# The order of two tanh halves and a sigmoid on ScalarE in a recurrent step

**Trace summary.** The page is one execution under the profiler, slowest core; times in us unless marked ns, Lnnn a source line. Parts: engine busy times, 40 slices in busy tenths (PEclk is TensorE's granted clock), DMA queues, the critical chain, the costliest instruction groups (busy, mean ns, idle before and its releaser), DMA issues.

```text
span 1810.5 us, 96765 instructions
## 1 busy us (share of the span) xinstructions
PE 1678.8 (93%) x40057; PEld 1371.3 (76%) x40057; DVE 1128.8 (62%) x8425; ACT 807.6 (45%) x5624; POOL 11.5 (1%) x12
## 2 busy tenths in 40 slices
PE   2588799999999999999999999999999999999898
PEld 1467687787778778787878778787887878787776
DVE  8566565756666565666756566665756666575541
ACT  1244444444444444444444444444444444444342
POOL 2000000000000000000000000000000000000000
PEclk9776699999999999999999999999999999999788
DMA  4000000000000000000000000000000000000000
GB/s 192 6 4 9 3 4 9 4 12 4 12 4 3 12 4 12 4 12 4 3 13 3 12 3 12 4 4 12 3 12 4 13 3 4 9 7 3 6 4 7
DMA packets 9560, 20.76 MB, mean 11 GB/s; under 512 B 1536, under 2 KB 7712, under 8 KB 8864
## 3 DMA queue, kind: packets, MB, share of 16 engines
q1 hardware_dynamic: 9120, 14.58, 2.3%
HBM read 12.48 MB, written 2.10 MB: 8 GB/s over the span
## 4 chain that ended last, share of the span: by engine, by line
PE 90%; DVE 5%; ACT 3%; issue 2%; DMA 0%; SPq 0%; DVEq 0%
PE gates L334 59%; PE turn_b L398 8%; PE mm_b L389 4%; PE mm_c L309 3%; PE mm_a L389 2%; PE mm_a L290 2%; PE turn_a L389 2%; PE mm_b L290 2%; DVE h L833 2%; ACT so L612 2%; PE mm_c L290 1%; PE mm_b L390 1%; PE mm_a L323 1%; PE mm_b L323 1%; PE mm_c L323 1%
## 5 line engine op out<-in xcount | busy, mean ns | idle before, releaser
L334 PEld LDWEIGHTS gates<-h,wr_h 128*128 128x128 f16 x36864 | 996.3, 96 | 335.7 <-DVE h L833 312.7
L334 PE MATMUL gates<-h,wr_h 128*128 128x32 f16 x36864 | 1097.7, 177 | 74.9 <-DVE h L833 55.5
L608 ACT ACTIVATE fold<-gates 128x6 f32<-128x6 f32 x2048 | 285.3, 178 | 774.2 <-PE gates L334 774.2
L824 DVE TENSOR_TENSOR_SCAN cells<-fold 128x10 f32<-128x10 f32 x2048 | 285.8, 179 | 432.2 <-ACT fold L608 425.6
L833 DVE SCALAR_TENSOR_TENSOR h<-so,tc 128x2 f16<-128x2 f32 x2048 | 259.9, 161 | 187.9 <-ACT tc L616 162.5
L616 ACT ACTIVATE tc<-cells 128x2 f32<-128x2 f32 x2048 | 297.0, 196 | 0.0
L612 ACT ACTIVATE so<-gates 128x4 f32<-128x4 f32 x1024 | 178.4, 174 | 126.0
L398 PE MATMUL turn_b<-w_s,hid 128*128 128x256 f32 x512 | 175.4, 429 | 0.0
L837 DVE COPY fold<-cells 128x4 f32<-128x4 f32 x1024 | 169.4, 165 | 0.0
L840 DVE TENSOR_TENSOR h<-hist,h 128x4 f16<-128x4 f32 x1024 | 166.3, 162 | 3.3 <-issue 3.3
L835 DVE SCALAR_TENSOR_TENSOR hist<-so,tc 128x4 f32<-128x4 f32 x1024 | 163.4, 160 | 0.0
(11 more groups left out here) (144 smaller groups left out, 1012.6 us busy)
## 6 DMA issues: line engine op xcount, KB each, us to landing
w_s<-in_w SPq DMA_DIRECT2D x2, 2048.0 KB, 13.9
xt_s<-in_xt SPq DMA_DIRECT2D x16, 128.0 KB, 2.7
x_s<-in_x SPq DMA_DIRECT2D x16, 128.0 KB, 2.1
out<-y_s SPq DMA_DIRECT2D x16, 128.0 KB, 2.0
wq_s<-in_w_gu SPq DMA_DIRECT2D x3, 384.0 KB, 5.1
wr_s<-in_wr SPq DMA_DIRECT2D x1, 768.0 KB, 7.2
wk_s<-in_wk SPq DMA_DIRECT2D x1, 768.0 KB, 9.1
wq_s<-in_w_down SPq DMA_DIRECT2D x2, 352.0 KB, 7.6
```

The costliest lines, as they stand in the source:

```text
L334: return pe.matmul(sums[:, :, lane * B:(lane + 1) * B], wr_h[:, w, k, g * D + m * P:g * D + (m + 1) * P], h16[:, s % 2, piece, k].unsqueez ...
L608: act.activation(fold[:, m * B:(m + 1) * B].rearrange("p b i q -> p b (i q)")[:, :, 4:7], gates[:, m, col:col + 3 * B].rearrange("p (q b) ...
L824: v.tensor_tensor_scan(cells[:, m * B:(m + 1) * B].rearrange("p b i -> p (b i)"), half[:, :, 0], half[:, :, 1], 0.0, ALU.subtract, ALU.mul ...
```

**Old kernel.**

- time, median of 3 runs: 1807.51 us (1806.41 to 1809.02)
- the profiled execution: 1812.43 us, span 1810.5 us
- PE busy: 1678.8 us, 93%
- DVE busy: 1128.8 us, 62%
- ACT busy: 807.6 us, 45%
- mean granted clock of TensorE: 0.957 of full speed
- fold (L608, ACT): 2048 x 178 ns
- scan (L824, DVE): 2048 x 179 ns
- so (L612, ACT): 1024 x 174 ns
- tc (L616, ACT): 2048 x 196 ns
- h (L833, DVE): 2048 x 161 ns

**Computes.**

```python
x_proj = jnp.einsum('bli,ig->blg', x, Wk)

def step(carry, xp_t):
    c, h = carry
    gates = xp_t + h @ Wr
    f, o, g = jnp.split(gates, 3, axis=-1)
    sf = jax.nn.sigmoid(f)
    c_new = c * sf + (1.0 - sf) * jnp.tanh(g)
    h_new = jax.nn.sigmoid(o) * jnp.tanh(c_new)
    return ((c_new, h_new), h_new)

_, hs = jax.lax.scan(step, (c0, h0), jnp.swapaxes(x_proj, 0, 1))
```

**Change tried.** The first half's tanh moves ahead of o's sigmoid, which now stands between the two halves. The first product of h waits for the sigmoid, which is behind the first tanh on the same engine; the second product waits for the second tanh. `tc_ready` is raised once in a step instead of twice. The operations and their sizes stay.

```diff
@@ ScalarE, gate_functions @@
+                act.wait_ge(c_ready, KD * st + 1)
+                act.activation(tc[:, 0], cells[:, :B, NODE - 1], ACT.Tanh)
                 act.wait_ge(o_done, st + 1)
                 act.activation(so[:].rearrange("p k b -> p (k b)"), gates[:, 2, col:col + W], ACT.Sigmoid,
                                scale=1.0 / GATE_SCALE).then_inc(o_ready, 1)
-                for m in range(KD):
-                    act.wait_ge(c_ready, KD * st + m + 1)
-                    act.activation(tc[:, m], cells[:, m * B:(m + 1) * B, NODE - 1], ACT.Tanh).then_inc(tc_ready, 1)
+                act.wait_ge(c_ready, KD * st + 2)
+                act.activation(tc[:, 1], cells[:, B:, NODE - 1], ACT.Tanh).then_inc(tc_ready, 1)
@@ VectorE, cell @@
                 for m in range(KD):
-                    v.wait_ge(tc_ready, KD * st + m + 1)
+
+                    v.wait_ge((o_ready, tc_ready)[m], st + 1)
                     v.scalar_tensor_tensor(nxt[:, HIGH, m], so[:, m], H_SCALE, tc[:, m], ALU.mult, ALU.mult).then_inc(hi_ready, 1)
```

**Estimate beforehand.** Bound: the chain of scan, ACT's tanh and sigmoid, first product h and next step's first gate matmul. With h 0.038 us later per step, 778 steps give 30 us, taken as 28: 1836 us, range 1815 to 1855.

**Effect.** Change in run time: +0.95%.

The changed kernel takes 1824.42 us (median of 4 runs, 1822.92 to 1825.85) against 1807.69 us (1806.41 to 1809.02): 16.7 us more, ratio 1.0095 with a 95% interval of 1.0083 to 1.0107. It is slower.

The account below looks back on a forecast made before the run.

Parts of the forecast that it names:

- The bound: Inside a recurrent step: one chain of scan, ACT's tanh and sigmoid, first product h, next step's first gate matmul.
- the steps that TensorE ends: The 246 steps where TensorE's own background matmuls end last, or nearly so; few of them were to lose anything.
- the hand-over from DVE to ACT: Scan's end to first tanh's start: 0.034 to 0.06 us, taken from neighbouring hand-overs because no row shows it.
- the tanh gains little on its old place: First tanh, moved ahead of o's sigmoid, was to start only 0.02 to 0.05 us earlier than before.
- The sigmoid behind a tanh: o's sigmoid starts 0.095 us after the first tanh's start, near 907.39 instead of 907.26, and ends 0.174 us later.
- The count of steps: PE waits for h in 778 of 1,024 steps; 0.038 us later in each makes 30 us, taken as 28.
- The strongest case for the other side: Sigmoid 0.07 us behind the tanh, tanh within 0.02 us of scan's end: h 0.01 us earlier, about 1798 us; faster 0.06.

**Why the prediction was right in direction, and too high in size within its range.**

**The main cause.** The changed kernel is 16.7 us slower because the first instruction of ACT's pair now waits for the later of the pair's two inputs. The pair of first tanh and o's sigmoid takes ACT the same in either order, 0.266 to 0.268 us from the first start to the last end (before: sigmoid from 0.189, tanh to 0.457; after: tanh from 0.213, sigmoid to 0.479, all counted from the scan's start). Before, the pair could start when o's gates were there, 0.189 us after the scan's start, and the sigmoid began in the shadow of the scan. Now it waits for the scan's result, at 0.213. So h comes at 0.511 us instead of 0.489, and the median step takes 1.642 us instead of 1.621; 703 of 1,024 steps grew by as much. Pairs of runs that had the same number of matmuls for o, fewer or more than 12, and so earlier or later gates in both orders, show this as cause. With four matmuls less for o the old order took 1755.1 us and the new one 1817.4, a gap of 62.3 us (some 5 of them from a lower granted clock in the second). With four more they took 1910.2 and 1852.3, and the new order won by 57.9 us.

**The bound was read rightly.** The prediction took the chain scan, ACT, first product of h, first gate matmul as the bound, with the steps that TensorE ends as the exception. After the change TensorE's loads wait for h 779 times, as before, and steps of 1.695 us with expert work behind the gates did not change.

**The mis-sized term is the hand-over from DVE to ACT.** The prediction had the tanh start 0.034 to 0.06 us behind the scan's end, from the neighbouring hand-overs, and its sum went by the middle, 0.047. The tanh starts 0.213 - 0.179 = 0.034 us behind it, at the low end and 0.013 us sooner than the sum had it. At the 737 steps that its 28 us stand for (28 / 0.038) this alone is 9.6 us of the 11.3 us by which the predicted increase was too high. That the tanh gains little on its old place was right.

**The sigmoid behind a tanh came out right by luck.** The prediction placed it 0.095 us after the tanh's start and gave it its old duration of 0.174 us, which ends 0.269 us after the tanh's start. It started 0.111 us after it and lasted only 0.155, so it ended 0.266 us after. The two errors nearly cancel, so this term was only 0.003 us off, but they show that a start-to-start interval from one place and a duration from another must not be mixed. From end to end the traces agree better: a sigmoid of this size ends 0.062 us after the tanh ahead of it in the changed kernel, and 0.063 after it where one was put between the two tanh, though its durations there are 0.155 and 0.165 us; behind an idle ACT it is 0.173 or 0.174. In these two kernels each tanh that overlaps the instruction ahead of it ends 0.092 or 0.093 us after it. In total h came 0.022 us later instead of 0.038: 0.013 of the miss is the hand-over from DVE to ACT and 0.003 the pair. The steps grew by 0.021.

The Trainium skill, page "ScalarE: Activation LUTs", section "What ACT_TABLE_LOAD costs", says that ACTIVATEs back to back overlap by about 93 ns. The changed kernel agrees: 0.417 - 0.324 = 93 ns from the tanh to the sigmoid, and 102 ns from the sigmoid to the second tanh.

**The count of steps was nearly right.** The prediction charged 778 steps in full, 30 us, and took 28 us, which is 737 steps' worth. The recurrence grew by 15.4 us, which is 733 times 0.021. So close an agreement is partly luck: 703 steps grew by 0.021, 14.8 us, and 0.6 us of the rest is two steps that a lower granted clock made longer in that one trace.

**The strongest case for the other side** had the sigmoid start 0.07 us behind the tanh, as a tanh does behind a sigmoid. It starts 0.111 us behind it. The case also wanted the tanh within 0.02 us of the scan's end, and it starts 0.034 us behind it.

**Rivals.** A cost of alternating tanh and sigmoid is excluded: with one more tanh a step in ACT's idle time, and four changes of function a step instead of two, the kernel took 1806.6 us, ratio 1.0002 (0.9992 to 1.0011). The Trainium skill, page "ScalarE: Activation LUTs", section "Table sets: the hidden batching unit", lists tanh in the same set as sigmoid, so that no table is loaded between them; this run agrees, and its trace has two table loads in all, at 0.8 and 50.5 us, ahead of the recurrence. A cost of the second half is real but isn't this change's: with an extra sigmoid between the two tanh the kernel took 1830.5 us, because the low part of h came so late that TensorE stood for 0.028 us among its gate matmuls. In the changed kernel those matmuls start where they did, 0.414 and 0.439 us into the run of gate matmuls. The granted clock isn't the cause either: in 640 us in which it was full in both kernels but for 3.4 us in the changed one, the kernel before got through 1.1% more matmuls.

**What to carry to other kernels.**

When two short instructions of one engine both stand ahead of the same consumer, look at when each input is ready. Here the pair took the same time in either order (0.268 and 0.266 us), and the order with the earlier input first won each time. So put first the one whose input is ready first, and take both readiness times from the timeline, counted from a common event. Here a difference of 0.024 us between them, in a step repeated 1,024 times, decided the verdict, and making one input 0.1 us later turned it round. Add short overlapping instructions from end to end, not from a start interval and a duration that belong to different places.

**What the runs showed of the hardware.**

- The same sigmoid of 128x4 lasts 173 or 174 ns behind an idle ACT, 165 ns where it is put between two tanh, and 155 ns directly behind a tanh that itself had followed idle time. The first tanh lasts 204 ns after idle time and 196 behind a sigmoid that itself had followed idle time; the second tanh lasts 204 ns behind the added sigmoid.
- ACT followed DVE after 34 ns, DVE followed ACT after 32, TensorE followed DVE after 58.
- Four of the 36 small matmuls of a step take 0.1 us of TensorE, 102 us over 1,024 steps, and TensorE had shown as 93% busy. Leaving them out made the kernel 52.6 us faster where ACT takes the sigmoid first, since h then came 0.040 us earlier in each step, and only 7.0 us with the tanh first (1817.4 against 1824.4), where h didn't move.
- With the four left out and the tanh first, the granted clock fell from 2.4 to 1.2 GHz for 3.4 us at least once in every chunk from 2 to 14. With all 36 it did so once there in the changed kernel (at 747.8 us) and never in the kernel before.
